# Attention of three layers reordered: projections three pairs ahead, scores and values two, the output bias moved from GpSimd to TensorE

**Profile.** How to read it: one execution, slowest core, us unless ns; L and a number is a source line. 1 busy time by engine, 2 the same in 40 slices (tenths; PEclk the granted TensorE clock), 3 DMA queues, 4 the chain that set the end, 5 groups by cost and what they waited for, 6 DMA issues and landing times.

```text
span 711.9 us, 14835 instructions
## 1 busy us (share of the span) xinstructions
PE 560.1 (79%) x5041; PEld 421.6 (59%) x5041; DVE 372.0 (52%) x1118; ACT 297.5 (42%) x621; POOL 366.3 (51%) x389
## 2 busy tenths in 40 slices
PE   3689887866999278978888799578886859999990
PEld 2377776733777247646666566356665748866560
DVE  2717887870344466646646325475556583334343
ACT  2125665122333022435645343566555235455550
POOL 0556975362244352287762324758766157435551
PEclk9558998555899759969979589588888559999995
DMA  7570000038321591000000000457440023223226
GB/s 181 91 231 2 3 2 6 1 69 136 59 54 45 143 163 24 1 1 2 3 1 2 1 1 1 59 77 101 63 60 3 12 64 92 59 50 78 69 64 177
DMA packets 86382, 40.06 MB, mean 56 GB/s; under 512 B 48560, under 2 KB 82543, under 8 KB 86310
## 3 DMA queue, kind: packets, MB, share of 16 engines
q1 hardware_dynamic: 77478, 30.66, 20.8%
q0 software_dynamic: 3584, 6.36, 3.0%
q10 hardware_dynamic: 5248, 2.11, 2.0%
HBM read 28.99 MB, written 10.11 MB: 55 GB/s over the span
## 4 chain that ended last, share of the span: by engine, by line
PE 55%; issue 11%; DVE 10%; POOL 7%; ACT 7%; DMA 6%; SPq 3%; POOLq 0%; ACTq 0%; DVEq 0%
PE psT L356 6%; PE psC L931 5%; PE psC L726 4%; PE psL L356 3%; PE psS L908 3%; PE psS L685 3%; PE psO L726 3%; PE psQ L702 3%; PE psS L822 3%; PE psT L838 3%; POOL results L1398 3%; ACT pT L1076 3%; DMA work<-dispatched 3%; PE psO L356 2%; PE psQ L674 2%
## 5 line engine op out<-in xcount | busy, mean ns | idle before, releaser
L1303 POOL TENSOR_TENSOR work<-work,mx 128x1024 f32<-128x1024 f32 x48 | 90.6, 1904 | 72.0 <-DVE mx L1560 72.0
L1398 POOL DMA_INDIRECT results<-work x64 | 62.1, 971 | 91.2 <-DVE work L1847 71.1
L931 PE MATMUL psC<-expert_w,hT 128*128 (+2 forms) x480 | 70.9, 284 | 2.3 <-DVE work L1847 1.8
L1076 ACT ACTIVATE pT<-psT 128x512 f32<-128x512 f32 x96 | 53.7, 595 | 44.2 <-PE psT L356 42.9
L356 PE MATMUL psT<-first_tab,work 128*128 128x128 f32 x384 | 63.5, 320 | 7.7 <-ACT work L1069 7.7
L931 PEld LDWEIGHTS psC<-expert_w,hT 88*128 88x128 f32 (+1 forms) x480 | 59.7, 191 | 7.8 <-issue 4.3
L1398 POOL DMA_INDIRECT dispatched<-pay,slot x48 | 48.0, 1000 | 30.3 <-DVE slot L1793 16.5
L356 PEld LDWEIGHTS psT<-first_tab,work 128*128 128x128 f32 x384 | 53.4, 167 | 11.5 <-ACT work L1069 11.0
L908 PE MATMUL psS<-expert_w,xnF 128*128 x128 | 57.8, 534 | 0.1
L1560 DVE TENSOR_REDUCE mx<-work 128x16 f32<-128x1024 f32 x48 | 56.1, 1210 | 0.3
L1069 ACT ACTIVATE work<-work 128x1024 f32<-128x1024 f32 x48 | 50.6, 1054 | 3.3 <-POOL work L1303 3.2
(11 more groups left out here) (304 smaller groups left out, 1267.7 us busy)
## 6 DMA issues: line engine op xcount, KB each, us to landing
pay<-in_fside_Bx16xSxS SPq DMA_DIRECT2D x32, 256.0 KB, 5.6
work<-dispatched SPq DMA_DIRECT2D x64, 65.0 KB, 1.9
pay<-results SPq DMA_DIRECT2D x12, 256.0 KB, 4.5
expert_w<-in_L_ffn_W SPq DMA_DIRECT2D x1, 2048.0 KB, 9.4
expert_w<-in_L_ffn_W SPq DMA_DIRECT2D x8, 256.0 KB, 6.3
dispatched<-pad_row SPq DMA_DIRECT2D x17, 65.0 KB, 2.1
tok_in<-batch_scratch ACTq DMA_DIRECT2D x2, 512.0 KB, 8.6
results<-work POOLq DMA_INDIRECT x64, 2.3
```

The lines of the kernel that those rows point to most:

```text
L931: r = mm(psC[:, 0:D], hbT[q % 2][0:kk, f * P:(f + 1) * P], w, start=(f == 0), stop=(f == chunks - 1))
L1076: act(pT[i % 2][:, 4 * half:4 * half + 4, :].rearrange("p j q -> p (j q)"), psT[:, half, :], ACT.Copy).then_inc(a_pc, 1)
L1303: nc.gpsimd.tensor_tensor(sc[m], sc[m], mx[m][:, :].unsqueeze(2).broadcast_to([P, H, S]), ALU.subtract).then_inc(a_sub, 1)
L1398: nc.gpsimd.indirect_dma_start(dst, bass.IndirectOffsetOnAxis(ap=places, axis=0), src, None, bounds_check=limit, oob_is_err=False).then_in ...
```

**Timings so far.**

| what | value |
|---|---|
| device time, median of 3 runs | 706.23 us (705.92 to 708.12) |
| the profiled execution's own time | 713.74 us |
| its span | 711.9 us |
| mean granted TensorE clock | 0.81 |
| PE busy | 560.1 us, 79% of the span |
| DVE / POOL / ACT busy | 372.0 / 366.3 / 297.5 us |
| POOL subtractions of layer 0, start of the first and of the last pair's | 36.38 and 115.39 us |
| the same, layer 2 | 311.48 and 390.97 us |
| the same, layer 3 | 453.27 and 544.24 us |

**Computes.**

```python
def attention(x, kv, mask_or_bias):            # layers 0, 2, 3; 16 heads of 8, B=32, S=64, D=128
    q, k, v = heads(layernorm(x) @ Wq), heads(kv @ Wk), heads(kv @ Wv)      # layers 0 and 3 with biases
    scores = q @ k.T                           # layers 0, 3: scaled by 1/sqrt(8)
    # layer 0: masked keys -1e9; layer 2: + relative bias; layer 3: + side[B,16,S,S] + attn_mask, padding -inf
    return merge(softmax(scores) @ v) @ Wo     # layers 0 and 3: + bo
                                               # layer 0 transposes (S, D) of the merged heads first
x = x + attention0(x, ctx);  x = x + moe0(layernorm(x))            # 8 experts, top 1
x = x + linear1(layernorm(x), ctx); x = x + ffn1(layernorm(x))     # linear layer on x and mean of ctx; ternary FFN
x = x + attention2(x, ctx);  x = x + ffn2(layernorm(x))            # low-rank FFN
x = x + attention3(x, ctx);  x = x + moe3(layernorm(x))            # 8 experts, top 2, and a shared one
```

**Change tried.** PE, ACT, POOL and DVE get new orders within `attention`. `vals` has three buffers for two. Score groups 0 and 2 change banks. `add_bias` on POOL, which added the output bias to x in layers 0 and 3, is gone; `project_out` starts its PSUM group with a matmul of the identity and the bias instead. In the large hunks below the removed lines are left out, since the kernel above has them.

```diff
@@ -147,7 +147,7 @@
         qT = [sb(f"qT{n}", [P, CH]) for n in range(2)]
         kT = sb("kT", [P, CH])
         k_heads = [sb(f"k_heads{n}", [P, 4, CH]) for n in range(2)]
-        vals = [sb(f"vals{n}", [P, 2, 2, H, 9]) for n in range(2)]
+        vals = [sb(f"vals{n}", [P, 2, 2, H, 9]) for n in range(3)]
         work = sb("work", [P, 4 * H * S])
         work4 = work[:, :].rearrange("p (n c) -> p n c", n=4)
@@ -456,7 +455,7 @@
             return psS[r * S:(r + 1) * S, 0, :].rearrange("p (c h d) -> p c h d", c=4, h=H)[:, :, r:H:2, :]
-        score_bank = [psQ[:, :], psL[:, :], psS[:, 0, :], psS[:, 1, :]]
+        score_bank = [psS[:, 0, :], psL[:, :], psQ[:, :], psS[:, 1, :]]
         tail_bank = [psO, psC]
         OUT = slice(H * 9, H * 9 + P)
@@ -670,7 +669,7 @@
                 pe.wait_ge(a_ln, cg + 1)
                 if cg % 8:
                     pe.wait_ge(a_q, cg)
-                    pe.wait_ge(a_ev, 4 * max(cg - 2, cg // 8 * 8) + 1)
+                    pe.wait_ge(a_ev, 4 * max(cg - 2, cg // 8 * 8) + 3)
                 mm(psQ[:, 0:CH], w[:, 0, :], lnA[:, :], start=True, stop=True)
                 mm(psQ[:, CH:2 * CH], w[:, 1, :], ctxT[:, cg % 8 * CH:(cg % 8 + 1) * CH], start=True, stop=True).then_inc(a_qkp, 1)
@@ -678,7 +677,7 @@
                 w = (wqk0, wqkv2, w3T)[a]
                 if cg % 8:
-                    pe.wait_ge(a_ev, 4 * (cg - 1) + 3)
+                    pe.wait_ge(a_ev, 4 * (cg - 1) + 1)
                 for n in range(4):
                     at = cg % 8 * CH + n * S
                     for h in range(2):
@@ -735,15 +734,21 @@
                 out_at = tail_bank[i % 2][:, 0:P]
                 if a == 0:
                     pe.wait_ge(a_cat, i + 1)
-                    for h2 in range(2):
-                        r = mm(out_at, cat[i % 2][:, h2, :], wo0[:, h2, :], start=(h2 == 0), stop=(h2 == 1))
                 else:
                     pe.wait_ge(a_ct, i - 15)
-                    r = mm(out_at, catT[i % 2][:, :], wo2[:, :] if a == 1 else w3T[:, 3, :], start=True, stop=True)
+                if a != 1:
+                    mm(out_at, ident[:, :], bias_out[:, a // 2, :], start=True, stop=False)
+                if a == 0:
+                    for h2 in range(2):
+                        r = mm(out_at, cat[i % 2][:, h2, :], wo0[:, h2, :], start=False, stop=(h2 == 1))
+                else:
+                    r = mm(out_at, catT[i % 2][:, :], wo2[:, :] if a == 1 else w3T[:, 3, :], start=(a == 1), stop=True)
                 r.then_inc(a_out, 1)
             def attention(a):
                 first = 8 * a
+                if a != 1:
+                    pe.wait_ge(setup_ev, job_done("bias0" if a == 0 else "bias3"))
                 if a == 0:
                     ln_transposes(0)
@@ -751,50 +756,42 @@
                     project(0, 0)
                 values(a, first)
                 scores(first)
+                if a == 0:
+                    for t in range(TILES):
+                        r = mm(psC[:, 2 * t:2 * t + 2], tok_in[:, t * P:(t + 1) * P], dup_mask[:, 0:2 * DH:DH], start=True, stop=True)
+                    r.then_inc(ctx_summed, 1)
                 ln_transposes(first + 1)
                 project(a, first + 1)
...
+                values(a, first + 1)
+                ln_transposes(first + 2)
+                project(a, first + 2)
+                scores(first + 1)
+                for w in range(8):
+                    cg = first + w
+                    even, odd = 2 * cg, 2 * cg + 1
+                    transposes(even)
+                    if w:
+                        project_out(a, odd - 2)
+                    if w < 6:
+                        values(a, cg + 2)
+                    if w < 5:
+                        ln_transposes(cg + 3)
+                    apply_probs(even)
+                    if w < 5:
+                        project(a, cg + 3)
+                    if a:
+                        cat_transpose(even)
+                    transposes(odd)
+                    project_out(a, even)
+                    if a == 0 and w == 0:
+                        pe.wait_ge(ctx_summed, 2)
+                    apply_probs(odd)
+                    if w < 6:
+                        scores(cg + 2)
+                    if a:
+                        cat_transpose(odd)
+                project_out(a, 16 * a + 15)
             def ffn_ln(G):
@@ -1057,10 +1054,10 @@
             def v_copy(cg):
                 ac.wait_ge(a_vp, cg + 1)
-                if cg >= 2:
-                    ac.wait_ge(a_pv, 2 * cg - 2)
+                if cg >= 3:
+                    ac.wait_ge(a_pv, 2 * cg - 4)
                 for r in range(2):
-                    last = act(v_part(vals[cg % 2], r), v_product(r), ACT.Copy)
+                    last = act(v_part(vals[cg % 3], r), v_product(r), ACT.Copy)
                 last.then_inc(a_v, 1)
             def exponent(a, i):
@@ -1087,41 +1084,38 @@
                 ln_copy(first)
                 if a == 0:
                     ac.wait_ge(ld_qk, 16 * 5)
...
+                    ac.wait_ge(zeroed_v, 6)
                 if a == 2:
                     ac.wait_ge(pad_added, 4)
                 qk_copy(a, first)
                 v_copy(first)
                 ln_copy(first + 1)
                 qk_copy(a, first + 1)
...
+                v_copy(first + 1)
+                ln_copy(first + 2)
+                qk_copy(a, first + 2)
+                if a == 0:
+                    ac.wait_ge(ctx_summed, 1)
+                    act(ctx_sum[:, :], psC[:, 0:B], ACT.Copy).then_inc(ctx_summed, 1)
+                exponent(a, 16 * a)
+                for w in range(8):
+                    cg = first + w
+                    even, odd = 2 * cg, 2 * cg + 1
+                    p_copy(even)
+                    exponent(a, odd)
+                    if w < 5:
+                        ln_copy(cg + 3)
+                    if w < 6:
+                        v_copy(cg + 2)
+                    if a:
                         cat_copy(even)
+                    p_copy(odd)
+                    if w < 5:
+                        qk_copy(a, cg + 3)
+                    if w < 7:
+                        exponent(a, even + 2)
+                    if a:
                         cat_copy(odd)
...
             def logits_in(kind, g):
                 G, R = GROUPS * FFN[kind] + g, GROUPS * MOE[kind] + g
@@ -1338,25 +1326,34 @@
                 rows_rstd(first + 1)
                 if a != 2:
                     normalise_rows(1, first + 1)
...
+                rows_rstd(first + 2)
+                if a == 2:
+                    rows_rstd(first + 3)
+                if a == 2:
+                    side_sum(2)
+                    side_sum(3)
+                else:
+                    normalise_rows(2, first + 2)
+                    key_heads(first + 1)
+                    rows_rstd(first + 3)
+                subtract(16 * a)
+                if a != 2:
+                    normalise_rows(3, first + 3)
+                subtract(16 * a + 1)
+                for w in range(7):
+                    cg = first + w
+                    if w < 4:
+                        rows_rstd(cg + 4)
+                    if w < 6:
                         if a == 2:
...
+                            side_sum(2 * w + 4)
+                            side_sum(2 * w + 5)
                         else:
...
+                            key_heads(cg + 2)
+                    if w < 4 and a != 2:
+                        normalise_rows(w + 4, cg + 4)
+                    subtract(2 * cg + 2)
+                    subtract(2 * cg + 3)
             def ffn_ln(g, G, kind):
                 ln_rstd(f_stat, f_rstd, mvF, rsF, G, 4)
@@ -1581,8 +1579,6 @@
             def residual(a, i):
                 v.wait_ge(a_out, i + 1)
-                if a != 1:
-                    v.wait_ge(a_xb, i // 2 + (1 if a == 0 else -7))
                 ii = i % 16
                 xs = x[:, ii * D:(ii + 1) * D]
                 tt(xs, xs, tail_bank[i % 2][:, 0:P], ALU.add).then_inc(a_x, 1)
@@ -1601,12 +1597,16 @@
                     normalise_rows(0, 0)
                 if a == 1:
                     v.wait_ge(rel_in, 32)
-                wait_x(1)
-                a_stats(1, 8 * a + 1)
-                wait_x(2)
+                first = 8 * a
+
+                def stats_of(c):
+                    wait_x(c)
+                    a_stats(c, first + c)
+
+                stats_of(1)
                 if a == 2:
-                    normalise_rows(1, 8 * a + 1)
-                a_stats(2, 8 * a + 2)
+                    normalise_rows(1, first + 1)
+                stats_of(2)
                 if a == 0:
                     ternary_in()
@@ -1614,35 +1614,37 @@
                     m8 = mask_words[:, :, :].rearrange("p t k -> p (t k)").bitcast(U8)
                     ts_(cap0[:, :], m8, 3.0e38, NEG, ALU.mult, ALU.add).then_inc(cap_ready, 1)
                     v.wait_ge(cap_ready, 1)
...
```

(62 more changed lines are left out.)

**After the run.** The edit saved 5.5% of the run time.

| what | before | after |
|---|---|---|
| device time, median of 4 runs each | 707.17 us (705.92 to 709.22) | 673.65 us (665.87 to 676.99) |
| ratio | | 0.9449, 95% interval 0.9374 to 0.9524 |
| profiled execution: its own time / span | 713.74 / 711.9 us | 676.4 / 674.6 us |
| mean granted TensorE clock | 0.81 | 0.857 |

The ratio stands lower than the two medians do (0.953), because it leaves out the two slower runs of the changed kernel, 676.40 and 676.99 us, which lie over 1.5% above its fastest; the profile is of the first of them.

A forecast was written before the change was run, and what follows sets the result against it. PE, fullest but waiting in every pair, was taken as the limit, with a 9.2 us loop left and POOL as layer 3's floor. Savings of 13, 10 and 16 us, 39 in all, less 9 for starts, net 30: 676 us, range 661 to 696.

The forecast's parts named there:

- Most of the 2.1 us a pair: Layer 2's steady pairs: PE's waits for copied catT (1.27 us) and pT (0.80 us) mostly filled with other work.
- A loop of 9.2 us: Apply, concat, maximum, subtraction, exponent, transposes, copy and back remains; layer 2 goes from 79.5 to 67 us, minus 13.
- seven steps: The steps between the first and last subtraction of a stage, over which the forecast summed its savings, 39 us.
- Layer 0 saves 10 us: Layer 0's steps go from 79.0 to about 69 us, mostly from the 19.8 us first step.
- Layer 3 is bounded by POOL: POOL's 9.4 us a pair and gaps set layer 3's floor; 91.0 us become 7 x 10.7 = 75, minus 16.
- The longer start of a stage: One more projection, values and scores before the first transposes give back about 3 us a stage, 9 in all.
- POOL's bias addition: POOL loses add_bias, 0.73 us a pair; PE gains 32 bias matmuls, 0.5 us a pair.
- The clock was called uncertain: Denser PE may keep 2.4 GHz; falling to 1.2 GHz for two more pairs a stage costs 4 to 5 us each.

**Why the prediction came out right.**

The main cause: PE was the fullest engine of the attention stages and stood still inside every pair (in layer 2 for 1.27 and 0.80 us of 10.6, until ACT had copied the transposed result and the transposed probabilities), and the new order puts other pairs' work there. With all else of the changed kernel kept and the old order inside a pair put back on PE and ACT, the kernel took 1.0297 of the time before, where the changed kernel takes 0.9449. In a steady pair of layer 2 PE waited 2.07 us in that run, as long as before the change, though partly for other things. So the projections three pairs ahead and the scores two pairs ahead gain nothing without the order.

The order alone was not enough either, since each wait that it closed let another come up. With the output projections and cat transposes moved at the old depth, and nothing else, the kernel took 0.9973 of the time before, which is no difference, as the wait moved to the copy of the values. With a third values buffer added it took 0.9895, and layer 2's pair went from 10.6 to about 9.1 us, where the changed kernel has 8.8. With layer 3's rows normalised a pair earlier as well it took 0.9758, all with scores only one pair ahead. That is 2.4% of the 5.5%. The other 3.1% came with the full depth, and no run took it apart.

A second effect lies on top of the waits: the clock. The profiled span is 37.3 us shorter, but PE's idle time fell by only 13.8 us; its busy time fell by 23.5, from 560.1 to 536.6 us, with 32 matmuls more, at a mean granted clock of 0.857 instead of 0.81. The runs of the kernel before had 0.804 to 0.839, those with scores one pair ahead and the rows earlier 0.817 to 0.833, those of the changed kernel 0.840 to 0.859. With idle matmuls in the waits of the kernel before, and no work moved, the clock was 0.858 to 0.873 and the time 0.9862 of the one before. So a filled wait can pay twice, and about a quarter of the gain could be had by the clock alone. How much of the changed kernel's gain is clock stays open. The Trainium skill, TensorE: Matmul & The Clock Gate, section "What's actually happening", says that the throttled state is the default and activity releases it. The trace agrees: with the idle matmuls, behind the first step of a stage, layer 2 was granted 1.00 where it had been 0.90, and layer 3 1.00 where it had been 0.86.

What the prediction said, step by step:

- Most of the 2.1 us a pair that PE waits in layer 2 is filled. Held: 1.27 and 0.80 us became 0.57, the pair went from 10.62 to 8.80 us.
- A loop of 9.2 us from the products over concat, maximum, subtraction, exponent and transposes back to the products stays, and layer 2 comes to 9.5 us a pair. Mis-sized: layer 2 ran at 8.8, below the loop, and its seven steps came to 61.1 us, not 67; 18.4 us were saved where 13 were forecast. In layer 0 PE waits 0.6 us a pair for the exponent and the pair stays at 9.7 us (9.6 before), which would fit such a loop; no run tested it.
- Layer 0 saves 10 us, mostly in its first step. Held: 79.0 became 67.9 us, the first two steps 32.2 became 21.1. Before, ACT waited 9.1 us for the sum over the context and DVE 10.0 us for the first products, with the maxima of the next pair queued behind them. No run isolated this start, but two bear on it: with the new depth and the old order inside a pair, these two steps took 25.2 us, and with only idle matmuls in the old kernel the second step fell from 12.3 to 9.6, so that step's part is clock.
- Layer 3 is bounded by POOL and comes to 10.7 us a pair, 75 in all. The number held: 10.2 to 11.7, 73.6 in all. That POOL is what bounds it was not borne out. POOL still waited 0.7 us in a steady pair of 10.2, and with the bias addition back, 0.73 us more work on POOL, that pair was 10.15. In a steady pair of the changed kernel PE waits 1.1 us there ahead of the scores, until ACT has copied the next pair's keys.
- Layer 3's normalised rows were not named. They cost PE 2.8 us in the stage before the change and 8.0 us in four waits from 465 to 515 once the order was changed and the values buffer added; the new orders of DVE and POOL bring them earlier.
- The longer start of a stage gives back about 9 us. Outside the steps 9.6 us were given back, but 5.9 in the kernel that differs only in having the bias back on POOL, so the close fit is in part luck.
- POOL's bias addition goes and PE pays 0.5 us a pair. By its start times a bias matmul holds PE for 0.22 us, so 0.44 a pair, and the pair of layer 0 is 0.2 us longer for it. With the bias back on POOL the kernel took 0.9522 against 0.9449 of the time before, and the intervals overlap.
- The clock was called uncertain, and yet the sum counted on it: it set steady pairs of 9.5 and 10.7 us against totals of 79.5 and 91.0 us that held low-clock steps (12.6 and 14.4 us in layer 2, where the others take 10.6). With idle matmuls alone these totals were 75.5 and 84.9, so about 10 of the 29 us forecast for layers 2 and 3 were clock. The forecast called a steadier clock possible and counted it whole.

The total was forecast 30 us below the kernel before. The ratio puts it 39 us below, near 667 us; the median of all four runs, 673.65 us, lies closer to the forecast of 676, and that closeness is luck. By the two profiles the stages gained 46.9 us where 39 were forecast, and the net is 37.3 us. So the direction and the main wait were foreseen and the gain was set too small, mostly in layer 2, by 5 us.

Between the kernel with filled waits, three values buffers and earlier rows at the old depth (0.9758) and the changed one (0.9449), the last five steps of the stages differ little in all, 145.0 against 141.6 us, and layer 3's are even shorter at the old depth (50.5 against 52.2). The first two are 81.0 against 61.0 us, of which part is given back by the later first subtraction. So what the full depth buys lies at the start of each stage, by the traces. The clock differs there too: the first steps of layers 0, 2 and 3 were granted 0.60, 0.50 and 0.50 at the old depth and 0.71, 1.00 and 0.69 in the changed kernel. No run told the two apart.

**What to carry to other kernels.**

Where one in-order engine is full and waits in every round, first list what could stand in each wait, then look for the buffer or the late producer that would turn it into a new wait: here the reordering alone was worth 0.3%, no more than the noise, with one more buffer 1.0%, with one producer moved a round earlier 2.4%. Lookahead without the reordering cost 3.0%. Count the start of a stage on its own: two of seven steps held 44% (20.7 of 46.9 us) of what the steps gained. And split the gain into idle and busy time of the full engine: here the busy time fell by 23.5 us while the work grew, at a higher granted clock, and a forecast by waits alone leaves that out.

**What the runs showed of the hardware.**

DVE's normalisation of 128x128 took 0.34 us in the median of the kernel before and up to 2.40 us when a POOL operation between SBUF tensors was running. In the run with the rows normalised a pair earlier, DVE's line and then POOL's of the same moment:

```profile
471.86 2.39 DVE L1533 TENSOR_SCALAR xnA<-x,mvA,rsA 128x128 f32<-128x128 f32 x1
474.17 0.24 DVE L1574 RECIPROCAL rsum<-psC 128x16 f32<-128x16 f32 x1
```

```profile
471.81 2.36 POOL L1322 TENSOR_TENSOR pay<-pay,add 128x1024 f32<-128x1024 f32 x1
474.13 1.90 POOL L1305 TENSOR_TENSOR work<-work,mx 128x1024 f32<-128x1024 f32 x1
```

POOL's operation had begun 0.05 us earlier, and the DVE operation ended 0.08 us behind POOL's end. The Trainium skill, SBUF — State Buffer, section "SBUF: two separate sides", says that a GpSimd operation and a VectorE operation in a two-port mode take the port pair that they share as an exclusive lock: whichever starts first has it for its whole instruction, and the other blocks. The trace agrees with that. In the run where DVE normalised ahead of the evacuation the same block lay on the path to the score bank, and layer 3's pair grew from 12 to 14.3 us.
